# Loads in a new order, the second pair's near products for both batches at once, and the last output by half batches

**Profiler page.** The page is one execution under the profiler, slowest core; times in us unless marked ns, Lnnn a source line. Parts: engine busy times, 40 slices in busy tenths (PEclk is TensorE's granted clock), DMA queues, the critical chain, the costliest instruction groups (busy, mean ns, idle before and its releaser), DMA issues.

```text
span 107.2 us, 1783 instructions; the slowest of 8 cores (105.6 to 107.2 us)
## 1 busy us (share of the span) xinstructions
PE 94.1 (88%) x553; PEld 78.7 (73%) x553; DVE 76.6 (71%) x166; ACT 56.3 (53%) x146; POOL 65.2 (61%) x81
## 2 busy tenths in 40 slices
PE   0559999999998999998899999999999999969900
PEld 0145787879988567887588999989888889948600
DVE  0056222877989999999999999963579895434780
ACT  4108946999999957996252965015200307033330
POOL 6000099609998003299989888688987498770330
PEclk9999999999999999999999999999999999999999
DMA  2879999980000000000000000000000000002132
GB/s 55 194 190 317 294 261 361 301 248 34 0 3 0 0 0 0 6 0 0 0 0 0 0 3 0 6 0 0 0 0 9 0 0 0 0 0 98 54 141 98
DMA packets 3056, 7.16 MB, mean 67 GB/s; under 512 B 354, under 2 KB 488, under 8 KB 3048
## 3 DMA queue, kind: packets, MB, share of 16 engines
q1 hardware_dynamic: 3048, 7.06, 21.8%
HBM read 6.01 MB, written 1.05 MB: 66 GB/s over the span
## 4 chain that ended last, share of the span: by engine, by line
PE 45%; DVE 19%; ACT 10%; POOL 9%; issue 8%; DMA 4%; POOLq 1%; SPq 1%; DVEq 1%; ACTq 0%
POOL acc L469 8%; PE attP L1066 5%; PE nearP L1049 4%; DMA stI<-in_stage 4%; PE tailP L1118 3%; PE attP L1108 3%; PE recP L1144 3%; PE nearP L1035 3%; PE tailP L1283 3%; DVE near L1520 3%; ACT near L632 2%; DVE prod L1549 2%; PE tailP L974 2%; PE nearP L960 2%; PE tailP L1108 2%
## 5 line engine op out<-in xcount | busy, mean ns | idle before, releaser
L469 POOL TENSOR_TENSOR acc<-acc,prod 128x416 f32<-128x416 f32 (+12 forms) x26 | 16.7, 642 | 6.2 <-POOL acc L469 3.4
L1569 DVE TENSOR_TENSOR prod<-nearP,gT 128x480 f32<-128x480 f32 (+14 forms) x30 | 12.0, 420 | 5.8 <-PE nearP L1049 4.3
L459 POOL TENSOR_TENSOR acc<-acc,prod 128x832 f32<-128x832 f32 (+12 forms) x13 | 14.6, 1124 | 1.9 <-POOL acc L459 1.5
L1049 PE MATMUL nearP<-ms,near 128*128 128x128 f32 (+4 forms) x64 | 11.9, 303 | 0.0
L1549 DVE TENSOR_TENSOR prod<-nearP,gT 128x448 f32<-128x448 f32 (+11 forms) x22 | 10.6, 515 | 0.4 <-PE nearP L1035 0.2
L1049 PEld LDWEIGHTS nearP<-ms,near 128*128 128x128 f32 x64 | 9.4, 190 | 1.2 <-DVE prod L1569 0.3
L492 POOL TENSOR_TENSOR lv<-mN,leave 128x512 f32<-128x512 f32 x4 | 5.4, 1358 | 7.4 <-ACT mN L806 7.4
L438 POOL TENSOR_TENSOR knl<-kn,knh 128x512 fp32r<-128x512 f32 x2 | 2.5, 1262 | 11.2 <-ACT knh L673 11.2
L1035 PE MATMUL nearP<-ms,near 128*128 128x256 f32 (+4 forms) x32 | 8.6, 356 | 0.2
L974 PE MATMUL tailP<-still 128*128 128x512 bf16 x17 | 5.9, 451 | 3.0 <-DVE still L1464 3.0
L1144 PE MATMUL recP<-gn,lv 128*128 128x256 f32 x32 | 8.0, 381 | 0.0
(11 more groups left out here) (217 smaller groups left out, 293.2 us busy)
## 6 DMA issues: line engine op xcount, KB each, us to landing
out<-y SPq DMA_DIRECT2D x4, 256.0 KB, 2.0
prod<-in_weights SPq DMA_DIRECT2D x1, 640.0 KB, 8.3
xT<-in_x_chn SPq DMA_DIRECT2D x2, 256.0 KB, 3.7
kT<-in_f_chn SPq DMA_DIRECT2D x2, 256.0 KB, 5.9
kn<-in_f_pos SPq DMA_DIRECT2D x2, 256.0 KB, 6.5
gT<-in_x_chn SPq DMA_DIRECT2D x1, 512.0 KB, 9.4
xn<-in_x_pos SPq DMA_DIRECT2D x2, 256.0 KB, 11.0
y<-in_f_chn SPq DMA_DIRECT2D x1, 512.0 KB, 11.6
```

Of the source, the lines that this page charges most:

```text
L459: pool.tensor_tensor(d, d, src, ALU.add).then_inc(near_pool, 1)
L469: pool.tensor_tensor(d, d, src, ALU.add).then_inc(near_pool, 1)
L1049: ins = pe.matmul(p[:, t * n:(t + 1) * n], near[:, j, t * P:(t + 1) * P], ms[:, pr, of(b)].rearrange("p (c k) -> p c k", k=CH)[:, :, 0:k], ...
L1569: dve.tensor_tensor(dst, src, gv, ALU.mult).then_inc(near_dv, 1)
```

**Old kernel.**

| what | before |
|---|---|
| median of three runs | 108.64 us (108.51 to 111.25) |
| profiled execution, its own time | 108.94 us |
| span of its slowest core (5) | 107.2 us |
| TensorE busy, of the span | 94.1 us (88%) |
| VectorE busy | 76.6 us (71%) |
| GpSimd busy | 65.2 us (61%) |
| ScalarE busy | 56.3 us (53%) |
| 62.0 to 95.4 us: TensorE, GpSimd, VectorE busy | 33.3, 26.3, 24.1 us |
| granted TensorE clock | 0.985 to 1.0 of full on every core |
| first scores (L1066) on TensorE | 11.18 us, for 5.45 us |
| epsilon's addition, one square at the end | 0.22 us, 0.38 us |
| last near addition of GpSimd ends | 95.4 us |
| HBM read, written | 6.01 MB, 1.05 MB |

**Computes.**

```python
# block 1: attention with a bias looked up by the batch's stage
q = x + braak_embed[stage][..., None]
x = x + softmax(einsum('bsd,btd->bst', q, key)) @ key

# block 2: recurrent gates
ctx = causal_ema(x, tau_ctx)                              # h = alpha * h + b_t
gated = x * sigmoid(concat([x, ctx]) @ Wg.T + bg)
mod = 0.5 + sigmoid(gelu(x @ Wn1.T + bn1) @ Wn2.T + bn2)  # 64 modulators
traces = [causal_ema(gated * mod[..., d], tau_d) for d in range(64)]
temporal = einsum('dbtc,dc->btc', traces, softmax(blend, axis=0))
gate = sigmoid(temporal @ Wtemp.T + btemp)
out = (gelu(x @ Wsoma.T + bsoma) * gate) @ Wout.T
x = x + (out - mean(out)) / sqrt(var(out) + 1e-5) * gamma + beta
```

**Change tried.**

- The stage numbers and the embedding are loaded ahead of all keys and queries; the rest of the loads, and the early work of every engine, get another order. The first bias goes to another PSUM tile, batch by batch.
- The second pair's near products and additions go by the same 24 units and 13 additions as the first pair's; `near_rows`, `add_rows` and `add_own_rows` are gone.
- The second pair's output, squares, root, scaling, finish and store go by half a batch, each half in a PSUM bank of its own. A 257th column of every bank holds a constant whose square brings in epsilon, so that the separate addition falls away.

```diff
@@ loads (SyncE) @@
             load_columns()
+            load_stages()
+            load_embedding()
+            load_kT(1)
             load_xT(0)
-            load_embedding()
-            load_stages()
+            load_kT(0)
             load_xT(1)
-            load_kT(0)
-            load_kT(1)
             load_kn(0)
+            load_next(xTs[1], x_chn[1], xT_in[NB])
             load_kn(1)
             load_weights(0)
...
-            store(1, 0)
-            store(1, 1)
+            store_half(0, 0)
+            store_half(0, 1)
+            store_half(1, 0)
+            store_half(1, 1)
+            def store_half(b, t):
+                sp.wait_ge(y_dv, 4 + b * ST + t + 1)
+                sp.dma_start(out[1][:, b, t], y[:, 1, b, t]).then_inc(y_out, 16)
@@ shared @@
+        squares = sb("squares", [P, NB * ST, D + 1])
+        def half(b, t, n=0):
+            return (nearP[t] if b == 0 else attP[:, t])[:, 0:D + n]
@@ GpSimd @@
                 def add(j):
-                    i = j - 1 - OWN
-                    need(pool, near_dv, DONE[j])
-                    need(pool, own_dv, OWN)
+                    i = s * NADD + j - 1 - OWN
+                    need(pool, near_dv, s * NU + DONE[j])
+                    need(pool, own_dv, (s + 1) * OWN)
                     need(pool, near_pool, i)
...
-                def add_rows(b, j):
...
+                def inverse_root_half(q):
+                    need(pool, sq_act, NB * ST + q + 1)
+                    pool.tensor_tensor(rstd[:, s - 1, q:q + 1], var[:, s - 1, q:q + 1], negHalf[:, q:q + 1], ALU.pow)\
+                        .then_inc(rstd_pool, 1)
...
+            last.add(3) ... last.add(8)
+            last.inverse_root(0)
+            last.add(9) ... last.add(15)
             second.residual_beta()
-            last.add_rows(0, 14) ... last.add_rows(1, 15)
             last.inverse_root(1)
-            final.inverse_root(0)
-            final.inverse_root(1)
+            final.inverse_root_half(0) ... (3)
@@ ScalarE @@
+                def squares_half(b, t):
+                    q = b * ST + t
+                    need(act, o_ps, NB + q + 1)
+                    act.activation(squares[:, q, :], half(b, t, 1), ACT.Square, scale=D ** -0.5,
+                                   accum_out=var[:, s - 1, q:q + 1]).then_inc(sq_act, 1)
@@ TensorE @@
                 def near_unit(u):
...
-                    need(pe, near_dv, u - 1)
+                    need(pe, near_dv, s * NU + u - 1)
...
-                def near_rows(b, j):
...
+                def output_half(b, t):
+                    need(pe, sg_dv, (s - 1) * 2 + b + 1)
+                    pe.wait_ge(eps_dv, b + 1)
+                    at = slice(b * S + t * P, b * S + (t + 1) * P)
+                    for k in range(CT):
+                        ins = pe.matmul(half(b, t), soma[:, pa, k, at], WoF[:, k, :], start=(k == 0), stop=(k == CT - 1))
+                    ins.then_inc(o_ps, 1)
...
             last.far_rows(0)
-            last.near_rows(1, 12)
-            last.near_rows(1, 13)
+            last.near_unit(22)
+            last.near_unit(23)
             last.far_rows(1)
-            last.near_rows(1, 14)
-            last.near_rows(1, 15)
             final.temporal_rows(0)
             final.temporal_rows(1)
-            final.output_rows(0)
-            final.output_rows(1)
+            final.output_half(0, 0)
+            final.output_half(0, 1)
+            final.output_half(1, 0)
+            final.output_half(1, 1)
@@ VectorE @@
                 def sum_far_rows(b):
-                    need(dve, near_pool, NADD * (1 if s == PAIRS - 1 else b + 2))
+                    need(dve, near_pool, NADD * s)
...
+                def scale_half(b, t):
+                    need(dve, sq_act, NB * ST + b * ST + t + 1)
+                    dve.tensor_tensor(y[:, pa, b, t, :], half(b, t), gammaB, ALU.mult).then_inc(scaled_dv, 1)
+                def keep_eps(b):
...
+                    for t in range(ST):
+                        ins = dve.memset((nearP[t] if b == 0 else attP[:, t])[:, D:D + 1], (EPS * D) ** 0.5)
+                    ins.then_inc(eps_dv, 1)
+                def finish_half(b, t):
+                    q = b * ST + t
...
+                    dve.scalar_tensor_tensor(
+                        out=y[:, pa, b, t, :], in0=y[:, pa, b, t, :], scalar=rstd[:, s - 1, q:q + 1],
+                        in1=x2b[:, pa, b, t, :], op0=ALU.mult, op1=ALU.add).then_inc(y_dv, 1)
...
+            last.near_unit(23)
+            final.keep_eps(0)
             last.scale(0)
+            final.sum_far_rows(0)
             last.scale(1)
+            final.keep_eps(1)
             final.sum_far_rows(1)
             last.finish(0)
+            last.finish(1)
             final.gate_rows(0)
             final.gate_rows(1)
-            last.finish(1)
...
+            final.scale_half(0, 0)
+            final.finish_half(0, 0)
...
```

More of the change, by code:

```diff
@@ L496, in inverse_root @@
                 def inverse_root(b):
-                    need(pool, sq_act, (s - 1) * 4 + 2 * b + 2)
+                    need(pool, sq_act, 2 * b + 2)
                     pool.wait_ge(c_half, 1)
@@ L514, in _ @@
             keys_low(0)
-            gate_weights()
+            queries()
+            keys_low(1)
+            gate_weights_low(0)
+            hidden_weights_low()
+            first.residual_beta()
             mods_weights()
[L517 to L520, removed]
             gate_weights_low(1)
@@ L523, in _ @@
             near_powers(14)
+            gate_weights()
             next_keys_low()
+            both_weights_low()
             soma_weights_low()
-            first.residual_beta()
+            near_low(12)
             first.leaving(0)
-            near_low(12)
-            both_weights_low()
             second.add(3)
@@ L545, in _ @@
             second.leaving(0)
[L546 to L552, removed]
-            second.leaving(1)
[L554 to L557, removed]
-            second.residual_beta()
[L559 to L574, removed]
+            second.leaving(1)
+            last.add(3)
+            last.add(4)
+            last.add(5)
+            last.add(6)
+            last.add(7)
+            last.add(8)
+            last.inverse_root(0)
+            last.add(9)
+            last.add(10)
+            last.add(11)
+            last.add(12)
+            last.add(13)
+            last.add(14)
+            last.add(15)
+            second.residual_beta()
             last.inverse_root(1)
-            final.inverse_root(0)
-            final.inverse_root(1)
+            final.inverse_root_half(0)
+            final.inverse_root_half(1)
+            final.inverse_root_half(2)
+            final.inverse_root_half(3)
         @block.scalar
@@ L877, in _ @@
[L877 to L881, removed]
+            near_high(5)
+            near_high(6)
+            keep_leave()
+            near_high(7)
+            near_high(8)
+            near_high(9)
+            hidden_weights_high()
             gate_weights_high()
-            near_high(5)
             first.x2_high(0)
             first.x2_high(1)
-            near_high(6)
+            near_high(10)
@@ L900, in _ @@
             first.first_mods_high(0)
             first.first_mods_high(1)
-            near_high(11)
+            second.prob_high(0)
             first.gate_tanh(0)
             first.gate_tanh(1)
+            both_weights_high()
             first.first_keep_mods(0)
-            second.exps(0)
+            first.first_keep_mods(1)
             second.exps(1)
+            soma_weights_high()
+            second.prob_high(1)
             near_high(12)
-            second.prob_high(0)
-            first.first_keep_mods(1)
@@ L926, in _ @@
             second.context_high(0)
+            centred_output()
             second.hidden_gelu()
@@ L948, in _, with first_bias @@
             final.tanh_rows(1)
-            final.squares_rows(0)
-            final.squares_rows(1)
+            final.squares_half(0, 0)
+            final.squares_half(0, 1)
+            final.squares_half(1, 0)
+            final.squares_half(1, 1)
         @block.tensor
         def _(pe):
-            def first_bias():
+            def first_bias(b):
                 pe.wait_ge(c_hot, 1)
                 pe.wait_ge(embed_in, 16)
[L959 to L962, removed]
+                pe.matmul(recP[:, b, 0:S], hot[:, b:b + 1].to_broadcast([NSTAGE, P]), emb[0:NSTAGE, :],
+                          start=True, stop=True).then_inc(c_first_ps, 1)
             def next_bias():
@@ L1023, in near_unit @@
                     if u == 0:
-                        need(pe, ms_dv, NB)
+                        need(pe, ms_dv, NB + s)
                     if s == 0:
@@ L1305, in _ @@
             spin(tailP[:, 1])
-            first_bias()
+            spin(tailP[:, 1])
+            spin(tailP[:, 1])
+            spin(tailP[:, 1])
+            spin(tailP[:, 1])
+            first_bias(0)
```

(163 more changed lines are left out.)

276 lines of the change are left out of this document (107 added, 169 removed).

**Forecast.** It took a small transfer to bound the start, gapless TensorE 62 to 95.4 us, then a serial tail. Terms -2.2 - 3.3 - 1.8 + 2.0 - 1.2 = -6.5 us, from 108.64 to 102.1 us; stated 102.3 us, range 99.8 to 105.2.

**Effect.** Change in run time: -2.9%.

The kernel after takes 105.73 us (median of four runs, 105.47 to 111.19) against 108.95 us for the kernel before beside it. The ratio is 0.9707, with a 95% interval of 0.9616 to 0.9799: faster, but by half of the 6.5 us that were forecast, and above the range. The profiled execution took 105.77 us, its slowest core (3) 104.0 us of span. The medians count every run; the ratios leave out those in which one die's cores took over 1% longer at a lower clock, of the kernel after the runs of 105.70 and 111.19 us.

The account below looks back on a forecast made before the run.

Parts of the forecast that it names:

- The stages, sent first, gain 2.2 us: Kernel start: stage numbers loaded first land some 3 us earlier, of which 2.2 us is credited at the end.
- TensorE saves 3.3 us in the second pair: Second pair's near products: 64 matmuls in 11.9 us become 32 in 8.6 us, 3.3 us less on full TensorE.
- The sums end close behind the far products, 1.8 us gained: Second pair's GpSimd sums: 26 half additions become 13, ending close behind the far products instead of about 2 us later; 1.8 us credited.
- The second temporal product adds 2.0 us, the halves take 1.2 us off: Tail: batch 0's temporal product, hidden before, is exposed, 2.0 us added; output by halves shortens the closing chain by 1.2 us.
- strongest counter-case: VectorE swallows start's gain, sums end at 95 us, exposed temporal product stays: 109.4 us; chances 0.07 within 2%, 0.03 slower.

**Why the prediction was wrong: the start lost time instead of gaining it, and the end grew more than forecast.**

The forecast was 102.3 us (99.8 to 105.2); the kernel took 105.73 us. The direction was right, the sum was 3.3 us too good. Nearly all of that is the start: forecast as 2.2 us gained, it lost 0.95 us on the slowest cores. The stretch of the near sums gained 5.7 us (5.1 forecast), and the end behind it grew by 1.54 us (0.8 forecast); these two misses nearly cancel.

The main cause of the measured gain is the second pair's near products for both batches at once, together with the end by half batches that makes up for what they expose. From the first near product to the last near addition it was 57.93 us and is 52.24 us. With the near products alone put into the kernel before, the stretch was 53.61 us, so 4.3 us of the 5.7 us are their own, but the end grew by 2.5 us and the kernel kept 1.3 us of it (ratio 0.9878). With the end by half batches added it kept 3.0 us (ratio 0.9723), and the kernel after 3.2 us (0.9707). The other 1.4 us of the stretch came with the new order of the lists, as they went again when start and middle were put back; the later start of that order takes them back in part (0.7 us on the slowest cores) or in full (1.45 us by the medians of the cores).

**"The stages, sent first, gain 2.2 us": failed.** This is the step that put the time above the range. Two things were wrong in it. The stages were not alone: with only stages and embedding sent first in the kernel before, the stages were read 3.26 us earlier, but the bias waited for the embedding, the scores began 0.86 us earlier, and the first near product 1.23 us earlier (107.77 us in the run, ratio 0.9862). And the kernel after did not keep that: its near products begin 0.95 us later than before. VectorE's list was the cause for a good part of it. `near` is split into a high and a low half; twelve of the low halves are VectorE's work, and all of them are due before the second near product. From the end of the first residual to the first near product it was 15.14 us instead of 13.68 us, and the list left eleven of the twelve, 0.4 to 0.5 us each, behind the first attention, where the kernel before had nine. With five of them moved into VectorE's idle stretches that part took 14.10 us, the near products began 1.39 us earlier and the kernel took 104.66 us. I had noted that ScalarE and VectorE are dense after the scores and credited 2.2 of 3 us, but had not counted what the new list puts there. The order of the loads did not make the difference: with queries loaded ahead of keys again the first scores began at the same 10.04 us on most cores, the near products at 38.58 us instead of 38.44 us, and the time stayed (105.45 us).

**"TensorE saves 3.3 us in the second pair": mis-sized.** The term, for 64 near matmuls that become 32, was read off as 11.9 less 8.6 us, the matmuls of the second pair before and of the first pair. With this part alone in the kernel before, both pairs' near matmuls took 18.1 us together, in the kernel after 19.2 us, against 20.5 us: 2.4 and 1.3 us less. By the end of TensorE's near and far products, counted from the first near product, the saving with this part alone was 2.2 us (93.54 - 37.49 = 56.05 us before, 91.76 - 37.90 = 53.86 us).

**"The sums end close behind the far products, 1.8 us gained": right.** GpSimd's sums ended 1.9 us behind TensorE's far products and end with them now; alone this gave 2.1 us. Together the two terms gave 4.3 of 5.1 us alone. That the stretch gained 5.7 us in the kernel after is not their merit: 1.4 us came from the order of the middle lists, for which the prediction had no term.

**"The second temporal product adds 2.0 us, the halves take 1.2 us off": the mechanism right, the first size too small.** The temporal product of the pair's first batch, once hidden under the sums of the second, now follows the sums. With the old end, by whole batches, behind the new sums the end grew by 2.5 us (11.78 to 14.29 us). With half batches it took 12.9 to 13.0 us on the cores with the full TensorE clock, about 1.4 us less, and 13.3 us on the slowest core, whose output matmuls had a lower granted clock (0.81). What I had not seen is a chain that stood in no term: GpSimd's residual addition (2.35 us) now lies behind the last near addition, the root of the first pair's second batch waits for it, VectorE's finish of that batch waits for the root, and the gating of the second pair's first batch, for which the output matmuls wait, stands behind that finish on VectorE, 0.77 us after its tanh. The chain of waits after shows it:

```profile
90.63 2.35 POOL x2b L480
92.98 0.37 POOL var L505
93.35 0.07 issue
93.43 0.82 POOL rstd L507
94.31 0.09 issue
94.42 0.25 issue
94.67 0.48 DVE y L1621
95.15 0.61 DVE soma L1579
95.81 2.28 PE nearP L1122 x8
```

With that addition moved ahead of the near sums the gating started 0.03 us after its tanh and the end took 12.16 us, 0.7 us less than at the full clock in the kernel after. That run lost more elsewhere (106.68 us): VectorE's addition of two SBUF tensors beside the moved one took 3.18 us instead of 1.15 us. So the chain is shown, and a gain from moving it to that place is not.

The prediction's strongest counter-case, that VectorE swallows the start's gain and the sums come late, was half of what happened: the start's gain was swallowed, for a good part on VectorE. The sums did not come late for that.

What stays open: 0.4 of the 1.5 us that the kernel after loses between the first attention and the near products, why the near matmuls of the kernel after sum to 1.1 us more than those of the same products alone, and which of the middle lists' changes gave the 1.4 us.

**What to carry to other kernels.**

A transfer that lands earlier gains only what the next operand in line allows (here the embedding), and keeps it only if the fixed lists of all engines still do their side work in the waits; count the entries that a new list puts behind the wait before crediting the gain. When two halves of a batch are joined to save work, the part of the tail that was hidden behind the other half's work is exposed: price it with its neighbours on the same engines, here a residual addition and a finish that had always been early. Before work is moved into an idle stretch of GpSimd, look for additions of two SBUF tensors on VectorE in it: here one of them grew by 2.0 us, and the kernel became slower.

**What the runs showed of the hardware.**

In these traces VectorE and GpSimd held each other up where VectorE added two SBUF tensors. VectorE's addition of two SBUF tensors (128 x 960) took 1.15 us with GpSimd idle, and 3.18 us when GpSimd's residual addition (2.37 us), moved ahead of the near sums, had begun 0.21 us ahead of it: it ended 1.02 us behind GpSimd's end (72.28 us), as if it had only then begun. The other way round, in the kernel after, GpSimd's subtraction of 128 x 512 took 2.16 us beside such an addition of VectorE, and 1.29 us without. The lines are of the kernel after; the last is VectorE's addition with GpSimd idle:

```profile
44.93 1.08 DVE L1565 TENSOR_TENSOR acc<-acc,prod 128x896 f32<-128x896 f32 x1
...
45.00 2.16 POOL L409 TENSOR_TENSOR near<-Hw,near 128x512 fp32r<-128x512 f32 x1 [4.39 <-ACT near L632]
...
50.17 1.29 POOL L409 TENSOR_TENSOR near<-Hw,near 128x512 fp32r<-128x512 f32 x1
...
69.78 1.15 DVE L1565 TENSOR_TENSOR acc<-acc,prod 128x960 f32<-128x960 f32 x1
```

The Trainium skill, "SBUF — State Buffer", section "SBUF: two separate sides", says that a VectorE instruction with two SBUF inputs and a GpSimd instruction that reads SBUF lock one shared pair of ports, and that whichever starts first holds it for the whole instruction while the other blocks. The traces agree, with 3.18 us against 1.15 us.

TensorE's clock was granted in full in most stretches. With queries loaded ahead of keys again, TensorE of the slowest core did nothing from about 17 to 19.5 us, and from then to 22 us the granted clock was 0.50 (the lower level, 1.2 GHz); the columns are the stretch, then busy time of each engine, the granted clock and the DMA's share and GB/s:

```profile
17.00:18.00 1.00, 0.00 (x0) 0.00 (x0) 0.89 (x3) 1.00 (x4) 1.00 (x1) 1.00 0.89 305
18.00:19.00 1.00, 0.00 (x0) 0.00 (x0) 0.45 (x2) 1.00 (x2) 1.00 (x2) 1.00 0.94 344
19.00:20.00 1.00, 0.47 (x2) 0.50 (x3) 0.00 (x0) 0.13 (x1) 1.00 (x2) 0.51 1.04 397
20.00:21.00 1.00, 1.00 (x7) 1.00 (x6) 0.00 (x0) 0.00 (x0) 1.00 (x2) 0.50 1.05 383
```

At the end of the kernel after, the slowest core had a granted clock of 0.81, between the two levels, on average from 96.5 to 101 us, behind a wait of 0.63 us. Its two groups of output matmuls took 2.28 and 2.27 us, and 1.99 and 1.89 us in the run with GpSimd's residual addition moved ahead of the near sums, at the full clock; from the first to the last output matmul it was 4.4 us against 3.7 us. One other core had the same 0.81, the other six 0.95 to 1.0, with a wait as long on some of them. From the last near addition to the end it was 13.2 and 13.3 us on the two cores and 12.9 to 13.0 us on the six. So 0.3 to 0.4 us of the slowest core's end go with its clock, and the order of the entries is the same on all eight; what decides which cores it meets is not shown.

The pace of the first matmuls separates the cores too. In the kernel after the four bias matmuls began at 5.2 to 5.4 us on every core; on six cores they took 2.07 us and the scores began at 10.04 us, on two they took 1.13 and 1.35 us and the scores began at 8.78 and 9.40 us. These two cores ended first, with spans of 101.5 and 102.3 us against 103.3 to 104.0 us. The granted clock reads 1.00 for the bias matmuls on all eight, so the traces show the pace and not its cause.
